# A scan kernel in which TensorE's products are grouped by kind: two chunks at a time in the chunk pass, two pairs of chunks at a time in the carry pass

### What does this kernel compute?

```python
def _selective_scan(us, dts, As, Bs, Cs, Dsr, dtb):
    dt = jax.nn.softplus(dts + dtb)
    decay = jnp.exp(dt * As)
    xu = dt[..., None] * us
    ...
    def step(h, inp):
        dec, xu_t, b_t, c_t = inp
        h = dec[:, :, None, None] * h + xu_t[..., None] * b_t[:, :, None, :]
        y = jnp.einsum('bkdn,bkn->bkd', h, c_t)
        return (h, y)
    ...
    return ys + us * Dsr
```

### What does the change do?

In the chunk pass TensorE's list goes by pairs: each operation is done for both chunks of a pair before the next kind begins, and the offsets become whole pairs. In the carry pass it takes two pairs of chunks at a time. The operations, their waits, the buffers and the lists of the other engines stay as they are.

```diff
-                    skewed([(0, turn_u_later), (0, log_decay), (-2, add_state), (-3, inner)])
+                    def by_pair(op):
+                        def both(p):
+                            for c in (2 * p, 2 * p + 1):
+                                op(c)
+                        return both
+
+                    skewed([(0, by_pair(turn_u_later)), (0, by_pair(log_decay)), (-1, by_pair(add_state)), (-2, by_pair(inner))], NP)
                     ph.end()
...
-                    skewed([(0, turn_c), (-1, carry)], NP)
+                    def two_pairs(op):
+                        def both(k):
+                            for p in (2 * k, 2 * k + 1):
+                                op(p)
+                        return both
+
+                    skewed([(0, two_pairs(turn_c)), (-1, two_pairs(carry))], NP // 2)
                     ph.meet(wait=o == 0)
```

### Where does the old version spend its time?

The page is one execution under the profiler, slowest core; times in us unless marked ns, Lnnn a source line. Parts: engine busy times, 40 slices in busy tenths (PEclk is TensorE's granted clock), DMA queues, the critical chain, the costliest instruction groups (busy, mean ns, idle before and its releaser), DMA issues.

```text
span 1540.0 us, 45849 instructions; the slowest of 8 cores (1525.8 to 1540.0 us)
## 1 busy us (share of the span) xinstructions
PE 1396.3 (91%) x19928; PEld 967.8 (63%) x19928; DVE 864.5 (56%) x1312; ACT 704.0 (46%) x1546; POOL 540.3 (35%) x705
## 2 busy tenths in 40 slices
PE   6899999289999999989989999983899999999897
PEld 6878863055655765656888788531566467555577
DVE  3421248968771238994453213499577513599754
ACT  2344307345663436764334441263366444367551
POOL 6000005614653206774220000065066341168641
PEclk9999959689999999999979997796899999999999
DMA  4000000001000001010010000000010000000001
GB/s 78 1 1 1 1 0 0 0 2 24 4 3 2 2 1 24 4 34 12 12 31 2 1 1 1 0 0 1 1 24 4 3 2 2 15 10 4 2 3 42
DMA packets 25733, 13.84 MB, mean 9 GB/s; under 512 B 24704, under 2 KB 25280, under 8 KB 25408
## 3 DMA queue, kind: packets, MB, share of 16 engines
q1 hardware_dynamic: 24336, 10.62, 3.4%
q10 hardware_dynamic: 1200, 0.30, 0.1%
HBM read 4.57 MB, written 3.15 MB: 5 GB/s over the span
## 4 chain that ended last, share of the span: by engine, by line
PE 72%; DVE 19%; issue 6%; ACT 2%; DMA 1%; DVEq 1%; ACTq 0%; SPq 0%; PEldq 0%
PE bank L889 9%; DVE arena L1407 9%; PE bank L655 6%; PE bank L643 6%; PE bank L834 6%; PE bank L726 5%; PE bank L872 5%; PE bank L738 3%; PE bank L799 3%; DVE r L1487 3%; PE bank L524 3%; PE bank L623 3%; PE bank L772 3%; PE bank L820 3%; PE bank L668 3%
## 5 line engine op out<-in xcount | busy, mean ns | idle before, releaser
L1229 POOL TENSOR_TENSOR arena<-wsuf,arena 128x96 f32<-128x96 f32 x256 | 146.9, 593 | 181.2 <-ACT wsuf L1084 181.2
L1110 ACT ACTIVATE arena<-bank 128x384 f32<-128x384 f32 x256 | 126.1, 493 | 128.1 <-PE bank L799 128.0
L383 POOL TENSOR_TENSOR arena<-arena 128x384 f32<-128x384 f32 x128 | 137.2, 1072 | 120.2 <-ACT arena L1110 118.8
L1487 DVE TENSOR_TENSOR r<-a,tri 128x768 f16<-128x768 f16 x256 | 176.7, 691 | 3.6 <-PE bank L799 3.6
L834 PE MATMUL bank<-arena 128*32 128x64 f32 x3072 | 164.1, 291 | 2.1 <-issue 1.9
L1532 DVE TENSOR_TENSOR arena<-arena,bank 96x512 f32<-96x512 f32 x64 | 63.8, 997 | 181.0 <-PE bank L889 181.0
L1407 DVE SCALAR_TENSOR_TENSOR arena<-arena,wconv 96x1024 f32<-96x1024 f32 x72 | 147.5, 2058 | 18.7 <-ACT arena L1020 16.7
L726 PE MATMUL bank<-arena,wbc 128*128 128x512 f32 x128 | 97.3, 895 | 57.4 <-DVE arena L1417 55.9
L889 PE MATMUL bank<-arena 32*32 32x128 f32 x3072 | 139.6, 274 | 1.6 <-ACT arena L1154 1.6
L1229 POOL TENSOR_TENSOR arena<-ecum,arena 128x96 f32<-128x96 f32 x256 | 99.9, 414 | 117.2 <-PE bank L872 110.1
L1044 ACT ACTIVATE arena<-arena 96x256 f32<-96x256 f32 x256 | 137.6, 539 | 2.6 <-DVEq L344 2.6
(11 more groups left out here) (171 smaller groups left out, 2303.4 us busy)
## 6 DMA issues: line engine op xcount, KB each, us to landing
arena<-dec SPq DMA_DIRECT2D x4, 780.0 KB, 6.7
arena<-in_x SPq DMA_DIRECT2D x2, 1536.0 KB, 11.4
out<-arena SPq DMA_DIRECT2D x8, 384.0 KB, 3.0
cst<-in_consts SPq DMA_DIRECT2D x1, 483.0 KB, 4.1
wbc<-in_wbc SPq DMA_DIRECT2D x1, 192.0 KB, 4.4
arena<-in_W2T ACTq DMA_DIRECT2D x1, 144.0 KB, 4.9
arena<-in_W ACTq DMA_DIRECT2D x1, 144.0 KB, 12.2
w1t<-in_W1T SPq DMA_DIRECT2D x1, 144.0 KB, 12.4
```

What stands on the lines that cost most here:

```text
L383: return eng.tensor_tensor(mk[:, c % WRING].rearrange("p (t r) -> p t r", r=R), ee[:, c % WRING].rearrange("p (t r) -> p t r", r=R), gm3[: ...
L1229: return tt(own_rows(c), rc(weight)[:, c, :].rearrange("p (g r) -> p g r", g=HALF).unsqueeze(3).broadcast_to((128, HALF, RH, N)), tok3[:, ...
L1487: v.tensor_tensor(r16[:, c % 2].rearrange("p k (t r) -> p k t r", r=R), a16[:, :, R * c:R * c + R].unsqueeze(2).broadcast_to((128, 2, Q, R ...
```

### How fast was the old version?

| | |
|---|---|
| time, median of 3 runs | 1550.68 us (1548.37 to 1607.87) |
| profiled execution: time / span of the slowest core | 1541.78 us / 1540.0 us |
| spans of the 8 cores | 1525.8 to 1540.0 us |
| granted TensorE clock of the cores | 0.933 to 0.950 of full speed |
| TensorE busy (matmul) | 1396.3 us, 91% |
| VectorE busy | 864.5 us, 56% |
| ScalarE busy | 704.0 us, 46% |
| GpSimd busy | 540.3 us, 35% |

### Faster or slower?

The kernel now needs 10.9% more time.

The changed kernel takes 1715.95 us (median of 4 runs, 1714.98 to 1716.48) against 1549.53 us before in the same session: a ratio of 1.109 (95% interval 1.106 to 1.112), 166 us slower. The forecast was 1678 us, 1610 to 1740.

The account below looks back on a forecast made before the run. TensorE was taken to set the pace, with VectorE also full by columns. Longer pairs add 58 us by rows and 90 by columns, less 16 in the carry pass and a few for the ends: +127, 1678 us (1610 to 1740).

Parts of the forecast that it names:

- The saving in the carry pass: Carry pass: fewer turns between kinds of product save 0.26 us of gaps per two pairs, some 16 us in all.
- the ring: Chunk pass: VectorE and TensorE take turns, since scaling waits for `inner`; 3.9 us per pair by rows, 4.7 by columns.
- VectorE's average work: Chunk pass by rows: scale, spread, scale, weigh, spread of a pair, 73.01/97 of 2.98 us, taken as 2.25 us.
- TensorE's part: Chunk pass: `log_decay` to `add_state` 0.42 us, on to `inner` 0.55, `inner` 0.64; with handovers 1.65 us per pair.
- The same by columns: Chunk pass by columns: 4.7 us per pair (+1.6), taken as +1.4 as VectorE's slow copies should shorten; 90 us.
- The clock: Both passes: risk that new idle time lowers the granted clock, then 1.00; no size given.
- The saving in the chunk pass: Chunk pass: fewer turns between kinds of product save an estimated 0.4 us of gaps per pair.
- the case for the other side: VectorE gets its slot early enough, saved gaps show: 54 us chunk pass, 16 carry, about 1500 us; 0.05 for over 2% faster.

### Why was the prediction right, and where its sizes were off?

What was forecast: slower by 127 us, because moving `inner` to the end of a two-chunk step makes VectorE's scaling wait for it and TensorE's next step wait for VectorE. Measured: slower by 166 us, ratio 1.109, and that is the main cause.

- **The cause.** The chunk pass rose by 194 us over four passes. In the trace VectorE waits 1.8 us per pair for the slot that `inner` gives back, and TensorE 0.77 us for VectorE. With `inner` moved to the front of the step (one pair earlier), and all pairing kept, the kernel took 1555.99 us instead of 1715.95. With the order of the change kept and eight slots instead of four for the two buffers that `inner` reads, it took 1559.27. Each removes nearly all of the loss against 1546.2 us before, so the main cause is the late return of those slots. In the traces of core 4 the four chunk passes take 429 us before, 623 in the changed kernel, and 463 with `inner` first: 160 of the 194 us. The rest is covered by the wait of the last point below, which added 0.59 us per pair once the slots were free.
- **The saving in the carry pass.** Forecast 16 us, from 0.26 us of gaps per two pairs. Measured 0.29 us per two pairs (3.20 to 2.91), 20 us over the four passes in the traces; with the carry pass changed alone the kernel took 1531.6 us against 1546.2. This term was right but for its size. The Trainium skill, "TensorEngine Tiling (Array Packing)", section "Key Properties", says that a change of tiling mode drains TensorE; the trace agrees in kind, since here 32x32 products alternate with full-height transposes and half as many turns gave the 0.29 us back.
- **The step that was too small: the ring's length.** The forecast had 3.9 us per pair by rows, from VectorE's average work of 2.25 us and 1.65 us of TensorE's part. Measured: 4.39. VectorE's part took 2.58 us, mostly because its weighing (`weigh_g_main`) took 0.95 us instead of 0.55, in 26 of 30 pairs in the middle of the first row pass: `inner` also releases GpSimd's weighing, which begins 0.51 us ahead of VectorE's and takes 1.04 us. The Trainium skill, "SBUF — State Buffer", section "Summary: rules for kernel authors", says that when a VectorE operation has two SBUF inputs and a GpSimd one reads SBUF, the second to issue blocks until the first is done. The trace agrees: VectorE's weighing ended 0.42 us after GpSimd's, and took 0.55 us in the kernel with `inner` first, where it ran before GpSimd's. TensorE's part with handovers took 1.81 us: its products are as forecast (1.61, measured 1.62), but the handovers between the engines took 0.19 us, not 0.04. With these two terms, 0.33 and 0.16 us more, the 3.9 are 4.39. The row passes rose by 82 us where 58 were forecast.
- **The same by columns.** The forecast took 4.5 us per pair (3.1 + 1.4). In the trace pairs alternate between 4.41 and about 5.3 us where the clock is full, 4.86 on average; in every second pair VectorE also adds up outputs (1.27 us). Less TensorE's 1.81 us, VectorE's part is 3.05 us, the size that the forecast had worked out before it took 0.2 us off for shorter VectorE operations. In the first column pass of core 4 the spreads (`spread_a`) did shorten, from 0.76 to 0.64 us on average, but the weighing rose from 0.70 to 0.76, and this part of the ring was no shorter. The column passes rose by 113 us where 90 were forecast, the lower clock below among it.
- **The clock, forecast as a risk only.** By columns the granted clock fell from 0.98 to 0.84 and many of the longer pairs took 5.8 to 5.95 us instead of 5.3. On average a pair took 5.14 and 5.06 us in the two column passes of core 4, against 4.86 at the full clock: an estimate of 15 us for both passes. With one product more per pair, in TensorE's wait between its two `log_decay`, the clock rose to 0.95 and the passes did not shorten, so this part isn't settled.
- **The saving in the chunk pass, 0.4 us of gaps per pair.** The sum did not use it, but the case for the other side, 1500 us, did, with 54 us. That does not follow from its own numbers, as 0.4 us is 26 us over the 64 pairs by rows and 51 over all 128. It was overrated besides: with `inner` first and the wait of the next point gone too, a pair takes 2.72 to 2.75 us by rows against 2.98, some 0.25 us less, and by columns 3.2 against 3.15, nothing less. That kernel takes 1517.78 us against 1545.75, and 20 of these 28 us are the carry pass.
- **A wait the prediction did not name.** Once the slots are free, `add_state` waits 0.59 us per pair for ScalarE's copy of the states, as that copy stands behind the exponential of the `log_decay` just issued. Moving the copy ahead of it took the kernel from 1555.99 to 1517.78 us. In the changed kernel this wait was hidden under the longer one: the copy ended 0.44 us before `add_state` began, right behind a `log_decay` that had waited for VectorE.

### What carries over to other kernels?

When the order of one engine's list is changed, follow each buffer whose last reader has moved, and ask on the other engines' lists what stands behind the wait for it: here a product moved to the end of the step cost 1.4 us per pair, and taking it alone one pair earlier brought 1.0 of that back. Taking items in groups of two makes a ring of four slots worth two steps, not four, so the distance between writer and last reader has to be counted in groups. And when one wait is gone, look for the next in the same place before judging the idea: with the slots freed the kernel came to 1556 us, and with one copy moved on a third engine to 1518, where the carry pass changed alone had given 1532 and the kernel before 1546.

### What did the runs show of the hardware?

The granted clock kept at 0.98 and 0.99 in the changed row passes of core 4, with TensorE idle in short stretches of at most 0.77 us per 4.39 us. In the column passes it fell to 0.84; there TensorE also had a stretch of 1.56 us in every second pair, while VectorE added up outputs (L1525). The timeline of such a step and the busy time in its slow part (the last but two is the granted clock), core 4:

```profile
705.08 1.27 DVE L1525 TENSOR_TENSOR arena<-arena,bank 96x512 f32<-96x512 f32 x1
...
707.17 0.44 PE L772 MATMUL bank<-cst,arena 96*128 96x96 f32 x2 [1.56 <-issue]
707.41 1.63 PE L799 MATMUL bank<-r,after 128*128 128x384 f16 x4
...
707.40:709.00 1.60, 1.60 (x6) 0.28 (x3) 0.76 (x2) 0.71 (x4) 0.35 (x1) 0.50 0.00 0
```

The four `log_decay` products run for 1.63 us there without a break, against 0.81 at the full clock in the kernel with `inner` first: the granted clock is 0.50, the level of 1.2 GHz instead of 2.4. The first two of them fill time in which TensorE would wait for VectorE; the later two, and `add_state` behind them (0.75 us instead of 0.62), lie on the ring, which has no slack. That idle time is what lowers the clock was supported, not proved, by the kernel with an extra product, whose clock rose from 0.84 to 0.95. It is not the stretch of 1.56 us by itself, for that kernel kept it (1.57 us at 709.65 on core 3, with the products behind it at their full speed): the product stood in the later wait.
